# FFN biases of all six layers formed in the prologue, a one-step integer seed for the reciprocal square root, and a later split of the first weights

## What was changed

The FFN biases of all six layers are formed once, in the prologue: the first weights of layers 1 to 5 are loaded into the frames' buffer, 36 small products run on TensorE after the product that completes the memory, and two sums on VectorE write `b1` for all layers. The clearing of the frames moves behind these products. The products and sums in the loop are gone, and `b1` has a place per layer. The seed of `rsqrt` takes one instruction (shift right, then exclusive or) in place of two, with the constants of the polynomial fitted to it, so `rsqrt` has 8 steps in place of 9. GpSimd makes the low half of layer 0's weights after all keys are scaled, and not ahead of that.

```diff
--- before.py
+++ after.py
@@ -58,9 +58,12 @@
-THIRD_A = 0.375 ** 0.5
-THIRD_B = -1.25 / THIRD_A
-RSQRT_OPS = 9
+SEED_BITS = 0x3FFFFFFF
+SEED_SCALE = 2.0 ** 62.4375
+THIRD_A = 2.0 ** 100, (0.375 * SEED_SCALE ** 5) ** 0.5 / 2.0 ** 100
+THIRD_B = -1.2515 * SEED_SCALE ** 3 / (0.375 * SEED_SCALE ** 5) ** 0.5
+THIRD_C = 1.8765 * SEED_SCALE
+RSQRT_OPS = 8
@@ -124,7 +127,7 @@
         prm = sb("prm", [P, LAYERS, L_END])
-        b1 = sb("b1", [P, 2, 2, 3])
+        b1 = sb("b1", [P, LAYERS, 2, 3])
         scl = sb("scl", [P, LAYERS, 4 * DH])
@@ -167,6 +170,7 @@
         wmod, wkv, woa = wo[1], w1[1][:, 0:256], w1[1][:, 256:384]
+        w1_early = [w1[0][:, :]] + [vf[:, :, :, :].rearrange("p a w n -> p (a w n)")[:, 2 * DI * j:2 * DI * j + 2 * DI] for j in range(LAYERS - 1)]
         stat6 = sb("stat6", [P, SEQ // P, 6])
...
@@ -301,7 +305,9 @@
             load_rest(0)
-            sp.wait_ge(cleared, 1)
+            for L in range(1, LAYERS):
+                sp.dma_start(w1_early[L], w1_d[L * P:L * P + P, :]).then_inc(in_w1_early, 16)
+            sp.wait_ge(frames_cleared, 1)
             sp.dma_start(v_scr[0:W, :], vf[0:W, 0, 0:2, :].rearrange("p w n -> p (w n)")).then_inc(zero_row, 16)
@@ -327,7 +333,6 @@
         def _(pool):
-            pool.memset(vf[:, :, :, :], 0.0).then_inc(cleared, 1)
             pool.memset(xT[:, 0:2], 0.0).then_inc(cleared, 1)
@@ -383,11 +388,12 @@
             tables(0)
+            pool.wait_ge(k_unit, GROUPS)
             for j in range(PARTS):
                 weights_low(0, j)
-
-            pool.wait_ge(k_unit, GROUPS)
             pool.memset(kT[:, :, :, :], 0.0).then_inc(cleared, 1)
+            pool.wait_ge(f_bsum, 1)
+            pool.memset(vf[:, :, :, :], 0.0).then_inc(frames_cleared, 1)
             for g in range(G):
@@ -457,7 +463,7 @@
             act.wait_ge(x3h_trans, 1)
-            act.wait_ge(cleared, 5)
+            act.wait_ge(cleared, 4)
             for half in range(2):
@@ -521,13 +527,13 @@
                 L = TILES[g][0]
-                act.wait_ge(f_bias, 2 * L + 2)
                 act.wait_ge(f_gate, g + 1)
...
                     act.activation(fg[0:KT[k], k, :], ps[0:KT[k], GATE_BANK, k * P:k * P + P], ACT.Gelu,
-                                   bias=b1[0:KT[k], L % 2, 1, k:k + 1]).then_inc(f_gelu, 1)
+                                   bias=b1[0:KT[k], L, 1, k:k + 1]).then_inc(f_gelu, 1)
             act.wait_ge(in_prm, 16)
+            act.wait_ge(f_bias, 2)
             for g in range(-2, G):
@@ -631,6 +637,16 @@
                       skip_group_check=True).then_inc(mem_summed, 1)
+            pe.wait_ge(in_w1_early, 16 * (LAYERS - 1))
+            pe.wait_ge(in_w1[0], 16)
+            pe.wait_ge(in_prm, 16)
+            pe.wait_ge(v_copied, GROUPS)
+            for L in range(LAYERS):
+                for h in range(2):
+                    for k in range(3):
+                        i, c0 = BIAS_COL + 6 * L + 3 * h + k, DI * h + P * k
+                        mm = pe.matmul(ps[0:KT[k], Y2_BANK, i:i + 1], w1_early[L][:, c0:c0 + KT[k]], prm[:, L, L_B:L_B + 1], start=True, stop=True)
+            mm.then_inc(f_bsum, 1)
             pe.wait_ge(x2h_done, 2)
@@ -754,22 +770,9 @@
-            def ffn_bias(L):
-
-                pe.wait_ge(in_w1[L % 2], 16 * (L // 2) + 16)
-                pe.wait_ge(in_prm, 16)
-
-                after(pe, f_x, 2 * FIRST_TILE[L])
-                for h in range(2):
-                    for k in range(3):
-                        i, c0 = 3 * h + k, DI * h + P * k
-                        mm = pe.matmul(ps[0:KT[k], Y2_BANK, BIAS_COL + i:BIAS_COL + i + 1], w1[L % 2][:, c0:c0 + KT[k]], prm[:, L, L_B:L_B + 1], start=True, stop=True)
-                mm.then_inc(f_bsum, 1)
-
             def ffn_variance(g):
...
-                pe.wait_ge(f_bias, 2 * TILES[g][0] + 2)
                 after(pe, f_x, 2 * g)
@@ -783,6 +786,7 @@
                 pe.wait_ge(f_xn, g + 1)
+                pe.wait_ge(in_w1[L % 2], 16 * (L // 2) + 16)
@@ -805,7 +809,8 @@
             pe.wait_ge(masks_ready, 3)
-            pe.wait_ge(cleared, 5)
+            pe.wait_ge(f_bias, 2)
+            pe.wait_ge(cleared, 4)
             for g in range(-2, G + 1):
@@ -815,8 +820,6 @@
                     transpose_o(g, 0)
-                    if g == FIRST_TILE[TILES[g][0]]:
-                        ffn_bias(TILES[g][0])
                 if staged:
@@ -871,11 +874,11 @@
-                yield from halved_exponent(y, s, a)
-                yield lambda: v.scalar_tensor_tensor(a, y, THIRD_A, y, ALU.mult, ALU.mult)
-                yield lambda: v.tensor_tensor(a, a, s, ALU.mult)
+                yield lambda: v.tensor_scalar(y.bitcast(I32), s.bitcast(I32), 1, SEED_BITS, ALU.arith_shift_right, ALU.bitwise_xor)
+                yield lambda: v.scalar_tensor_tensor(a, y, THIRD_A[0], y, ALU.mult, ALU.mult)
+                yield lambda: v.scalar_tensor_tensor(a, a, THIRD_A[1], s, ALU.mult, ALU.mult)
                 yield lambda: v.scalar_tensor_tensor(b, a, THIRD_B, a, ALU.add, ALU.mult)
-                yield lambda: v.scalar_tensor_tensor(y, b, 1.875, y, ALU.add, ALU.mult)
+                yield lambda: v.scalar_tensor_tensor(y, b, THIRD_C, y, ALU.add, ALU.mult)
                 yield lambda: v.scalar_tensor_tensor(a, y, -0.5, y, ALU.mult, ALU.mult)
@@ -1107,12 +1110,6 @@
-            def ffn_biases(L):
-                v.wait_ge(f_bsum, L + 1)
-                own, more = prm[:, L, L_BA:L_BA + 6].rearrange("p (h k) -> p h k", k=3), ps[:, Y2_BANK, BIAS_COL:BIAS_COL + 6].rearrange("p (h k) -> p h k", k=3)
-                v.tensor_tensor(b1[:, L % 2, :, 0:2], own[:, :, 0:2], more[:, :, 0:2], ALU.add).then_inc(f_bias, 1)
-                v.tensor_tensor(b1[0:KT[2], L % 2, :, 2:3], own[0:KT[2], :, 2:3], more[0:KT[2], :, 2:3], ALU.add).then_inc(f_bias, 1)
-
             def ffn_deviations(g, steps):
@@ -1134,12 +1131,11 @@
                 L = TILES[g][0]
-                v.wait_ge(f_bias, 2 * L + 2)
                 v.wait_ge(f_a, g + 1)
...
                     part = fg[0:KT[k], k, :]
-                    v.scalar_tensor_tensor(part, ps[0:KT[k], A_BANK, k * P:k * P + P], b1[0:KT[k], L % 2, 0, k:k + 1], part, ALU.add, ALU.mult).then_inc(f_ag, 1)
+                    v.scalar_tensor_tensor(part, ps[0:KT[k], A_BANK, k * P:k * P + P], b1[0:KT[k], L, 0, k:k + 1], part, ALU.add, ALU.mult).then_inc(f_ag, 1)
@@ -1163,8 +1159,13 @@
+            v.wait_ge(f_bsum, 1)
+            own = prm[:, :, L_BA:L_BA + 6].rearrange("p l (h k) -> p l h k", k=3)
+            more = ps[:, Y2_BANK, BIAS_COL:BIAS_COL + 6 * LAYERS].rearrange("p (l h k) -> p l h k", h=2, k=3)
+            v.tensor_tensor(b1[:, :, :, 0:2], own[:, :, :, 0:2], more[:, :, :, 0:2], ALU.add).then_inc(f_bias, 1)
+            v.tensor_tensor(b1[0:KT[2], :, :, 2:3], own[0:KT[2], :, :, 2:3], more[0:KT[2], :, :, 2:3], ALU.add).then_inc(f_bias, 1)
             v.wait_ge(x_edge, 1)
-            v.wait_ge(cleared, 5)
+            v.wait_ge(cleared, 4)
             for g in (0, 1):
@@ -1200,11 +1201,9 @@
                 if following:
-                    inv_norms(g + 1, (7, 8))
+                    inv_norms(g + 1, (7,))
                 if this:
                     output(g, 1)
-                    if g == FIRST_TILE[TILES[g][0]]:
-                        ffn_biases(TILES[g][0])
                 if staged:
...
                     rotate(g + 2, 1)
```

More of the change, by code:

```diff
@@ L186, in program @@
             sem(n) for n in ("in_cst", "in_qm", "in_vec", "in_wmod", "in_row", "in_wkv", "in_woa"))
-        in_tab, in_scl, in_prm, zero_row = sem("in_tab"), sem("in_scl"), sem("in_prm"), sem("zero_row")
+        in_tab, in_scl, in_prm, in_w1_early, zero_row = sem("in_tab"), sem("in_scl"), sem("in_prm"), sem("in_w1_early"), sem("zero_row")
         in_wqkv = [sem(f"in_wqkv{j}") for j in range(PARTS)]
@@ L199, in program @@
             sem(n) for n in ("attn1_out", "ln3_ready", "x3h_done", "x3h_trans", "x_started", "x_edge"))
-        w_high, w_low, tabs_ready, cleared, masks_ready = sem("w_high"), sem("w_low"), sem("tabs_ready"), sem("cleared"), sem("masks_ready")
+        w_high, w_low, tabs_ready, cleared, frames_cleared, masks_ready = (sem(n) for n in ("w_high", "w_low", "tabs_ready", "cleared", "frames_cleared", "masks_ready"))
         xs_high, xs_low = sem("xs_high"), sem("xs_low")
```

## The program it belongs to

```python
h = _layernorm(x) * (1 + ca) + sa
keys = keys / jnp.maximum(norm(keys), 1e-12)      # in fours, 32 per token
memory = jnp.cumsum(quat_mul(values, keys), axis=1)
retrieved = quat_mul(memory, quat_conj(keys)) / jnp.sqrt(positions)
x = x + ga * (h + (_layernorm(retrieved) * ln_g + ln_b) @ Wo.T + bo)
h = _layernorm(x) * (1 + cb) + sb
for i in range(6):
    # attention: q, k normalised to length 1 per head (16 heads of 64), rotated,
    # windows of 32 tokens, softmax
    h = attn_layer(shift_tokens(h), Wqkv[i], q_scale[i], k_scale[i], Wo[i]) + h
    xn = (t - mean) / sqrt(var + 1e-5) * g + bln                 # t = shift_tokens(h)
    a, gate = split(xn @ W1 + b1)
    h = a * gelu(gate) @ W2 + b2 + h
x = x + gb * h
```

## Where the time went without the edit

| | |
|---|---|
| time, median of 3 runs (lowest to highest) | 539.05 us (538.57 to 539.17) |
| the profiled execution | 537.95 us, span of its slowest core 535.8 us |
| busy: PE / PEld | 413.6 us (77%) / 338.5 us (63%) |
| busy: DVE | 402.0 us (75%) |
| busy: ACT | 323.2 us (60%) |
| busy: POOL | 297.1 us (55%) |
| chain that ended last | DVE 41%, PE 25%, ACT 19%, issue 10%, DMA 2%, POOL 1% |

### One profiled run, no edit

The page is one execution under the profiler, slowest core; times in us unless marked ns, Lnnn a source line. Parts: engine busy times, 40 slices in busy tenths (PEclk is TensorE's granted clock), DMA queues, the critical chain, the costliest instruction groups (busy, mean ns, idle before and its releaser), DMA issues.

```text
span 535.8 us, 12304 instructions; the slowest of 8 cores (532.7 to 535.8 us)
## 1 busy us (share of the span) xinstructions
PE 413.6 (77%) x4595; PEld 338.5 (63%) x4595; DVE 402.0 (75%) x1014; ACT 323.2 (60%) x592; POOL 297.1 (55%) x186
## 2 busy tenths in 40 slices
PE   2643426379889899898898898897988988988784
PEld 2532314258677678677777776785776776777663
DVE  4689854684887977978868868879779788688544
ACT  2540013365685686776876866866867757758540
POOL 3087102556665657676566856676765966465300
PEclk9775755797999999999999999999999999999985
DMA  6910005414244233554244543336431641341300
GB/s 168 275 52 0 1 0 181 134 53 106 77 122 99 76 105 80 160 129 109 81 119 107 172 120 83 117 80 184 135 80 43 164 114 42 80 103 57 80 1 15
DMA packets 24057, 52.28 MB, mean 98 GB/s; under 512 B 2720, under 2 KB 6816, under 8 KB 24000
## 3 DMA queue, kind: packets, MB, share of 16 engines
q1 hardware_dynamic: 24000, 51.51, 36.0%
HBM read 40.69 MB, written 10.81 MB: 96 GB/s over the span
## 4 chain that ended last, share of the span: by engine, by line
DVE 41%; PE 25%; ACT 19%; issue 10%; DMA 2%; POOL 1%; SPq 1%; DVEq 1%; ACTq 0%
PE ps L675 8%; PE ps L747 7%; DVE tr L1044 5%; ACT kT L492 4%; DVE pr L1072 4%; DVE mx L1066 4%; ACT L496 4%; PE ps L648 4%; ACT pr L500 4%; DVE od L1086 2%; ACT sq L471 2%; DVE fg L1142 2%; DVE rn L870 2%; DMA tr<-in_x 2%; PE ps L766 2%
## 5 line engine op out<-in xcount | busy, mean ns | idle before, releaser
L1044 DVE TENSOR_TENSOR tr<-ps,tabl 128x1024 f32<-128x1024 f32 x80 | 95.9, 1219 | 75.9 <-ACT sq L471 75.9
L357 POOL TENSOR_TENSOR u<-tr 128x512 f32<-128x512 f32 x80 | 100.0, 1272 | 61.2 <-DVE tr L1044 61.1
L370 POOL TENSOR_TENSOR u<-u,rn 128x1024 f32<-128x1024 f32 x40 | 75.3, 1903 | 58.4 <-DVE rn L881 58.4
L363 POOL TENSOR_TENSOR sq<-sq 128x1024 f32<-128x1024 f32 x20 | 47.6, 2378 | 58.0 <-ACT sq L471 57.9
L648 PE MATMUL ps<-whi,xs 128*128 128x512 f32 x240 | 78.1, 408 | 0.0
L648 PE MATMUL ps<-wlo,xs 128*128 128x512 f32 x120 | 57.8, 482 | 19.3 <-issue 12.4
L511 ACT ACTIVATE od<-ps 128x512 f32<-128x512 f32 x40 | 23.9, 598 | 80.0 <-PE ps L675 80.0
L492 ACT ACTIVATE kT<-ps 64x512 f32<-64x512 f32 x80 | 47.3, 591 | 15.1 <-PE ps L675 14.1
L648 PEld LDWEIGHTS ps<-whi,xs 128*128 128x128 f32 x240 | 47.4, 197 | 7.0
L471 ACT ACTIVATE sq<-ps 128x512 f32<-128x512 f32 x80 | 45.9, 598 | 9.8 <-PE ps L648 8.1
L731 PE MATMUL ps<-vf,pT 128*32 128x128 f32 x1280 | 43.0, 275 | 10.1 <-ACT pT L505 10.1
(11 more groups left out here) (178 smaller groups left out, 846.0 us busy)
## 6 DMA issues: line engine op xcount, KB each, us to landing
vf<-v_scratch SPq DMA_DIRECT2D x80, 256.0 KB, 5.4
v_scratch<-vs SPq DMA_DIRECT2D x20, 512.0 KB, 2.6
wraw<-in_wqkv SPq DMA_DIRECT2D x18, 512.0 KB, 4.6
wo<-in_wo SPq DMA_DIRECT2D x6, 512.0 KB, 7.0
w<-in_w SPq DMA_DIRECT2D x6, 341.0 KB, 7.6
w<-in_w SPq DMA_DIRECT2D x6, 192.0 KB, 6.9
tr<-in_x SPq DMA_DIRECT2D x3, 256.0 KB, 9.5
scl<-in_scl SPq DMA_DIRECT2D x1, 768.0 KB, 13.0
```

Of the source, the lines that this page charges most:

```text
L357: pool.tensor_tensor(uh[:, j, :, :, lo], th[:, j, :, 0, :, lo], th[:, j, :, 1, :, hi], ALU.add).then_inc(added, 1)
L363: pool.tensor_tensor(sh[:, :, 0, :], sh[:, :, 0, :], sh[:, :, 1, :], ALU.add).then_inc(folded, 1)
L370: pool.tensor_tensor(x, x, rn[:, g % 2, j * H:(j + 1) * H].unsqueeze(2).broadcast_to([P, H, DH]), ALU.mult).then_inc(done, 1)
L1044: v.tensor_tensor(tr[:, c, :, :].rearrange("p s (h d) -> p s h d", d=DH), q, cs, ALU.mult).then_inc(rotated, 1)
```

## Timing with the edit

Run time went down by 1.5%.

The changed kernel takes 530.25 us (median of 4 runs, 528.99 to 532.10) against 538.81 us (537.97 to 539.17) before: a ratio of 0.9846, 95% interval 0.9814 to 0.9878, or 8.6 us less. The profiled execution took 528.99 us, and its slowest core 527.2 us. One execution further down, 544.20 us with one die at a granted clock of 0.81 to 0.87 where the other executions have 0.91 and more, is left out of its kernel's figures.

The account below looks back on a forecast made before the run. No engine is full in the loop; a chain through VectorE, TensorE and ScalarE sets its 20.7 us step. Gains of 4.4 + 2 + 0.1, about 6.5 us, give 532.5 us, range 528.5 to 536.5.

Parts of the forecast that it names:

- the dropped norm step: Loop, inverse norms just ahead of the output product: one VectorE step fewer, about 0.22 us over 20 steps, 4.4 us.
- the bias products that leave: Loop, first step of each layer: 0.2 us for five layers and 1 us for the first, 2 us in all.
- The prologue: Before the loop: gains from later low weights and shorter norms mostly return as new waits; about nothing, 0.1 us.
- the later low weights: Prologue: about 6.7 us freed, most comes back, so the last quaternion product starts only some 2.7 us earlier.
- shorter norms: Prologue: inverse norms with one step fewer give 0.4 us.
- The new waits beside GpSimd: Prologue: 7.88 us of low weights meet the conjugate, row sums and gates on VectorE, then the key tile's clearing follows.
- the clearing of the frames, now behind the bias products: Prologue: 3.51 us of clearing lands in the last quaternion product or its norm, costing about 3 us.
- The products themselves: Prologue, TensorE: bias products take six times 1.33 us, 8 us, ahead of the frames' clearing.
- a way to a slower kernel: Products last 12 us or more, GpSimd work stops VectorE, another loop wait takes over: 541 us; slower given 0.06.
- VectorE's operations between SBUF operands wait for GpSimd's running instruction: Prologue: three steps took 2.58 us each beside the low weights, 0.56 after; moving that work frees three times 2.0 us.

## Afterwards

### Why the prediction was right, and where its sizes were off

The main cause is one VectorE instruction fewer in each step of the loop, at a place where TensorE waits for what comes next: most steps went from 20.69 to 20.47 us. With the two-step seed put back alone the kernel took 535.30 us, 5.05 us more, and the step was 20.69 us again; the 18 steps after the first took 372.7 us in place of 368.8, so 3.9 us come from this place, and most of the rest from the first step, where a stretch at the low TensorE clock (1.2 GHz) came back. With one VectorE operation more in each step, in a gap just behind, VectorE was busy 26 us longer and the kernel took 528.87 us, no more than without it. The second cause is the later place of the first low weights: put back early alone, the kernel took 534.44 us, 4.2 us more, and the loop began 4.4 us later.

The loop. The forecast was 4.4 us for the dropped norm step and 2 us for the bias products that leave, 6.4 in all; from its start to the end the loop took 441.9 us after 448.5, 6.6 less (medians of the cores). That the total fits is in part luck, because two errors cancel. For the 18 steps after the first about 5 us were forecast, and they gave 4.2 (373.1 to 368.8 us). For the first step about 1.2 us were forecast, and it gave 2.2: where the clock was high in both, 0.55 us came from the products (20.19 us with the biases back in the loop, 19.64 without), but a stretch at the low TensorE clock in this step also left six of eight cores, and it is worth 1.65 us where it falls (21.29 against 19.64). The forecast had no term for that stretch.

The forecast also added the norm step and the products as if each had its worth alone, 0.22 and 0.2 us in the first step of a later layer. Together they gave 0.45 us, but not each alone: layer 1's first step took 20.92 us before, 20.93 with the shorter seed and the products still there, 20.69 with the products gone and the old seed, and 20.47 with both changes. Other steps gave part of the gain back: the fourth took 20.75 us, and 20.48 with the biases back in the loop. What makes those few steps longer was not looked into.

The prologue. The forecast was about nothing, 0.1 us; it gave 2.65 us. This is the term that was mis-sized. The forecast had 2.7 us left from the later low weights, after most of their gain came back as new waits of VectorE, and 0.4 from shorter norms. These came about as forecast: from the start of the keys' inverse norms to that of the second layer norm it took 28.6 us in place of 31.6 (medians), and the second norm itself took 4.18 us in place of 4.38 where nothing stopped it. The new waits beside GpSimd were read rightly: on VectorE the conjugate of the keys took 2.39, the row sums 2.48 and the first gate operation 2.25 us. What was wrong is the step that followed, that the clearing of the frames, now behind the bias products, lands in the last quaternion product or its norm and costs about 3 us. The place was right and the cost too high. From the start of the second norm to its transposes it took 5.5 us in the median, and 4.2 with the biases back in the loop, so products and clearing together cost 1.3 us there (0 to 2.7 by core). The clearing begins when the products end, so one or the other can delay the transposes, never both in full. On the core where the products ended at 69.9 us, TensorE was held for 1.8 us after the norm was ready at 67.9, and the clearing met an idle VectorE. On a core where they ended at 66.0 us, one VectorE operation took 2.15 us in place of 0.60. On a third, where the norm was ready at 66.69 us and the products ended at 66.86, the transposes began at 66.74, held by neither. Another 0.7 us of the prologue's gain stands ahead of the keys' norms, and is less than the 1.3 us by which equal prologues differ.

The products themselves were priced at 8 us, six times 1.33 from the loop, and took 11.3 to 13.7 us, at a mean granted clock of 0.50 to 0.61. The forecast had named such a length, 12 us or more, as part of a way to a slower kernel; it came, and the loss did not: VectorE was still at work on the last quaternion product and the norm beside them (busy 8.84 of 12 us on one core).

The sentence "VectorE's operations between SBUF operands wait for GpSimd's running instruction" was too broad. While GpSimd cleared the frames, operations on two tensors ran in 0.16 us each; those on one tensor with a scalar waited to its end (2.15, 2.72 and 3.10 us). While GpSimd subtracted two tensors, those on two tensors waited as well, 2.58 us each (before the change). The Trainium skill, "SBUF — State Buffer", section "Who interferes with whom", states just that for VectorE: an operation with two SBUF inputs contends with a GpSimd instruction that reads SBUF and not with one that only writes, and one in a two-port mode contends with GpSimd. The trace agrees on the operations with two inputs; that those with one input ran in a two-port mode is not shown by any run. So the clearing stops only part of the norm, which is one reason why it cost less than 3 us.

The parts undone one by one cost 5.05, 4.2 and 2.1 us, 11.4 together, more than the 8.6 of the whole. Two overlaps are seen. The low-clock stretch of the first step, 1.65 us, came back on seven cores with the seed undone and on four with the biases back, and can count in both. And in the first step of a later layer the 0.22 us of the norm step counts in both too, since either one put back loses it. How much of the 2.8 us these explain, the runs don't tell, nor why the clock fell less often after the change. The time is that of the slowest core, and two of the eight still have the stretch in the profiled execution; they are its two slowest (527.2 and 526.6 us). So the slowest core gained 8.6 us, and the median core 9.2.

### What to carry to other kernels

On an engine that runs its list in order, an instruction saved ahead of what another engine waits for is worth its whole length in every step where that wait ends last (0.22 us here), and the same instruction in a gap is worth nothing; the wait behind it in the timeline tells which. Two savings in one step need not add up one by one: here the shorter seed gained nothing in the steps that still held the bias products (20.92 and 20.93 us), and its full 0.22 us once they were gone. After such a gain the chain moves (here to TensorE's value products), so the next one has to be read anew. When GpSimd's work is put elsewhere, list what VectorE does at the new place and whether that has one tensor operand or two; and what is held up in turn by two things that follow one another is charged once.

### What the runs showed of the hardware

TensorE's clock stayed low under full load. The stretch of the bias products on core 0 of the changed kernel (busy times, as above):

```profile
58.00:70.00 12.00, 12.00 (x65) 12.00 (x66) 8.84 (x31) 0.88 (x2) 0.06 (x1) 0.50 0.00 0
```

Matmul and weight load were busy for all of 12 us, with products of one column each, and the granted clock was 0.50 of 2.4 GHz throughout; it had fallen to that at 53.6 us, ahead of the first of them, while TensorE was idle between 52.4 and 54.3 us. In the kernel with the low weights early the clock of core 0 was 1.00 when these products began and fell to 0.50 at 66.8 us, in the middle of them, with TensorE busy 9.00 of 9 us (63 to 72 us). So a stretch that looks full in the profile can run at 1.2 GHz to its end, and its price has to be read from rows at that clock: 60 passes took 11.54 us here and 8.69 us where the low weights are made early and the mean granted clock is 0.71. In the loop, from 110 to 130 us on core 1, the clock was 1.00 with TensorE busy 15.98 of 20 us.

A VectorE operation of 128x4 elements on one tensor, 0.17 us by itself, took 2.72 us beside the clearing (core 0 of the kernel with one operation more): being small doesn't spare it. Columns of 128x1 with their scalars from SBUF, 0.21 to 0.27 us, ran beside GpSimd's sum of two tensors without a wait (258 to 260 us before).
